# Turning the integers of an x tile in its own turn, and three smaller edits in the h phase

**Trace summary.** The page is one execution under the profiler, slowest core; times in us unless marked ns, Lnnn a source line. Parts: engine busy times, 40 slices in busy tenths (PEclk is TensorE's granted clock), DMA queues, the critical chain, the costliest instruction groups (busy, mean ns, idle before and its releaser), DMA issues.

```text
span 2046.6 us, 28351 instructions; the slowest of 8 cores (2035.8 to 2046.6 us)
## 1 busy us (share of the span) xinstructions
PE 1965.9 (96%) x9244; PEld 954.7 (47%) x9358; DVE 1359.7 (66%) x1500; ACT 1095.1 (54%) x1165; POOL 469.6 (23%) x445
## 2 busy tenths in 40 slices
PE   3778999999999999999999999999999999999998
PEld 3766444444444444444444444444444444444443
DVE  6998323224787785565663655589888876788784
ACT  3987766564444446667775646664434432344341
POOL 0003001000233333242420685282011111011101
PEclk8887789999999999999999999999999999999999
DMA  9999979995899997999997898995466758767561
GB/s 311 338 340 333 309 251 299 331 318 177 275 298 306 294 305 219 290 296 301 302 308 262 284 330 279 323 295 169 154 236 219 239 179 273 263 209 248 177 215 62
DMA packets 154445, 543.27 MB, mean 265 GB/s; under 512 B 21564, under 2 KB 66620, under 8 KB 118364
## 3 DMA queue, kind: packets, MB, share of 16 engines
q1 hardware_dynamic: 56540, 371.93, 55.5%
q0 software_dynamic: 29152, 85.63, 13.7%
q10 hardware_dynamic: 68608, 83.91, 12.0%
HBM read 445.83 MB, written 95.55 MB: 265 GB/s over the span
## 4 chain that ended last, share of the span: by engine, by line
PE 91%; DVE 3%; DMA 2%; issue 1%; ACT 1%; DVEq 1%; SPq 0%; POOLq 0%; ACTq 0%
PE ps L893 60%; PE ps L965 26%; PE ps L1029 3%; DMA stg<-w1B 1%; PE ps L815 1%; PE ps L840 1%; DVE at L1067 1%; DMA wq<-w3B 1%; DVE at L1052 1%; DVE at L1075 1%; DVE at L1061 0%; DVEq L1053 0%; PE ps L827 0%; ACT qx L1475 0%; ACT stg L1482 0%
## 5 line engine op out<-in xcount | busy, mean ns | idle before, releaser
L893 PE MATMUL ps<-qx,wq 128*128 128x512 bf16 x5518 | 1231.8, 384 | 8.4 <-DVE at L1349 1.7
L893 PEld LDWEIGHTS ps<-qx,wq 128*128 128x128 fp8e4 x5632 | 555.9, 99 | 683.4 <-issue 71.4
L1486 ACT ACTIVATE stg<-stg,th 128x2048 int16<-128x2048 f32 x131 | 259.8, 1994 | 65.8 <-DMA stg<-w2B 32.1
L1482 ACT ACTIVATE stg<-stg 128x2048 f32<-128x2048 f32 x117 | 223.0, 1911 | 56.0 <-DMA stg<-w2B 34.9
L1616 ACT ACTIVATE at<-at,th 128x512 f32<-128x512 f32 x176 | 126.1, 717 | 228.6 <-DVE at L1334 226.1
L1334 DVE TENSOR_TENSOR at<-ps,at 128x512 f32<-128x512 f32 x128 | 88.1, 689 | 229.2 <-PE ps L893 183.7
L965 PE MATMUL ps<-at,qx 128*128 128x512 fp8e4 x1056 | 235.8, 379 | 0.1
L1195 DVE TENSOR_TENSOR stg<-stg,ev 128x1536 int16<-128x1536 f32 (+1 forms) x120 | 191.7, 1622 | 36.7 <-DMA stg<-h_scr 35.6
L1349 DVE TENSOR_TENSOR at<-ps,at 128x512 f32<-128x512 f32 x176 | 120.9, 687 | 125.0 <-PE ps L893 117.8
L1318 DVE TENSOR_TENSOR ps<-ps,ha 128x512 f32<-128x512 f32 x172 | 120.4, 700 | 124.7 <-ACT ha L1517 112.4
L1517 ACT ACTIVATE ha<-at 128x512 f32<-128x512 f32 x176 | 109.4, 622 | 171.7 <-DVE at L1349 160.0
(11 more groups left out here) (177 smaller groups left out, 1982.8 us busy)
## 6 DMA issues: line engine op xcount, KB each, us to landing
stg<-w2B SPq DMA_DIRECT2D x88, 1024.0 KB, 12.4
stg<-w1B SPq DMA_DIRECT2D x83, 1024.0 KB, 13.6
stg<-w3B SPq DMA_DIRECT2D x81, 1024.0 KB, 10.6
stg<-h_scr SPq DMA_DIRECT2D x60, 768.0 KB, 6.0
h_scr<-at ACTq DMA_DIRECT2D x176, 256.0 KB, 9.7
stg<-h_scr SPq DMA_DIRECT2D x60, 640.0 KB, 5.9
at<-bc_scr POOLq DMA_DIRECT2D x64, 384.0 KB, 10.7
a_scr<-at ACTq DMA_DIRECT2D x72, 256.0 KB, 16.3
```

Of the source, the lines that this page charges most:

```text
L893: return pe.matmul(bank(u)[:], wq_s((m, hb))[:, j:j + 128], qx[:, o:o + 512], start=(c == 0), stop=(c == NCC - 1))
L1482: sc.activation(stg_s(p), stg_s(p), AF.Abs, accum_out=mcol(p)).then_inc(s_pc, 1)
L1486: sc.activation(stgi(p), stg_s(p), AF.Copy, scale=wscale(PIECES[p][1])).then_inc(s_pc, 1)
```

**Old kernel.**

| what | value |
| --- | --- |
| median of 3 runs | 2043.92 us (2036.33 to 2145.73) |
| the profiled execution's own time | 2048.17 us |
| its span, slowest core (core 4) | 2046.6 us |
| spans of the 8 cores | 2035.8 to 2046.6 us |
| PE busy | 1965.9 us (96%) |
| DVE / ACT / POOL busy | 1359.7 / 1095.1 / 469.6 us |
| mean granted TensorE clock, core 4 | 0.973 |
| chain that ended last: L893 / L965 / L815 / L840 | 60% / 26% / 1% / 1% |

**Computes.**

```python
def act_quant(x):
    scale = 127.0 / jnp.clip(jnp.max(jnp.abs(x), axis=-1, keepdims=True), EPS)
    return jnp.clip(jnp.round(x * scale), -128.0, 127.0) / scale
def weight_quant(w):
    scale = 1.0 / jnp.clip(jnp.mean(jnp.abs(w)), EPS)
    return jnp.clip(jnp.round(w * scale), -1.0, 1.0) / scale
def bitlinear(x, w):
    return jnp.einsum('bsd,hd->bsh', act_quant(x), weight_quant(w))

xn = _layernorm(feat_patch)                       # 8 x 2048 x 2048
# recurrent branch: layer norm again, in_proj to 96 channels, conv of 3,
# silu, selective scan over 2048 steps, out_proj back to 2048, + xn
s = _L0_attn_ref(xn, ...)
# feed-forward branch: w1, w3 are 5632 x 2048, w2 is 2048 x 5632
g = silu(bitlinear(silu(bitlinear(xn, w1)) * bitlinear(xn, w3), w2))
out = xn + s * g
```

**Change tried.**

- TensorE turns the integers of tile t in turn t itself (they were turned in turn t+1), between two halves of the in_proj product of tile t-2.
- ScalarE copies the turned integers out right behind the turned tile, ahead of the weight sums of that turn.
- The h chunks get a fifth slot (the buffer `ha`, made half as large again), from chunk 8 on; the first 8 chunks keep the old order.
- In the h phase two casts instead of three stand ahead of the third eviction of a block; the rest follow behind it.
- The last output unit is evaluated in two halves of 256 columns, and its halves leave through the queues of ScalarE and SyncE.

```diff
+HSLOT = [n % NHS if n < 2 * NHS else (4, 0, 1, 2, 3)[(n - 2 * NHS) % 5] for n in range(NHP)]
+HUSE = [HSLOT[:n + 1].count(HSLOT[n]) for n in range(NHP)]
+HPREV = [max([j for j in range(n) if HSLOT[j] == HSLOT[n]], default=None) for n in range(NHP)]
...
-    ha = SB("ha", (128, 2 * HB))
+    ha = SB("ha", (128, 3 * HB))
...
-            if n >= NHS:
-                sy.wait_ge(s_hv, n - NHS + 1)
+            if HPREV[n] is not None:
+                sy.wait_ge(s_hv, HPREV[n] + 1)
+            elif HSLOT[n] == 4:
+                sy.wait_ge(s_hm, NT * NHB)
...
-        for n in range(NHC * NP2 + NHS):
+        for n in range(NHC * NP2 + 5):
...
-        def in_proj(t):
+        def in_proj(t, half):
...
-            for c in range(NCC):
+            for c in range(half * NCC // 2, (half + 1) * NCC // 2):
...
-            ins.then_inc(s_ip, 1)
+            if half == 1:
+                ins.then_inc(s_ip, 1)
...
-            if t >= 1:
-                turn_q(t - 1)
             if t == 2:
...
             if t >= 2:
-                in_proj(t - 2)
-        turn_q(NT - 1)
-        in_proj(NT - 2)
-        in_proj(NT - 1)
+                in_proj(t - 2, 0)
+            turn_q(t)
+            if t >= 2:
+                in_proj(t - 2, 1)
+        for t in range(NT - 2, NT):
+            in_proj(t, 0)
+            in_proj(t, 1)
...
-        final(4 * NQD - 1)
+        w = 4 * NQD - 1
...
+        for i, s in enumerate(halves):
+            v.wait_ge(s_g, w + 1 + i)
+            v.scalar_tensor_tensor(gw[:, s], po[:, s], mr[:, t:t + 1], gw[:, s],
+                                   ALU.subtract, ALU.mult)
+        v.drain()
+        for s in halves:
+            v.tensor_tensor(x[:, s], x[:, s], gw[:, s], ALU.add).then_inc(s_ev, 1)
...
                 z_out(t - 1)
+                q_out(t - 1)
             for p in PRO[t]:
                 sum_piece(p)
-            if t >= 1:
-                q_out(t - 1)
...
             if q >= 1:
-                casts(3)
+                casts(2)
             copy_out(q, P5, ps[3], 1, 0)
...
-        silu_out(4 * NQD - 1)
...
+        for s in (slice(0, 256), slice(256, 512)):
+            sc.activation(c[:, s], ps[(NQD - 1) % 2][:, s], AF.Silu, scale=hsd[:, t:t + 1]
+                          ).then_inc(s_g, 1)
+        sc.wait_ge(s_ev, 4 * NQD)
+        sc.dma_start(out=dr["out"][t * 128:(t + 1) * 128, cb * 512:cb * 512 + 256],
+                     in_=xu(4 * NQD - 1)[:, 0:256]).then_inc(s_ol, 16)
```

More of the change, by code:

```diff
@@ L451, in build_core_program @@
     SX2 = qx8[:, 43 * k1:48 * k1 + 512].bitcast(F16).rearrange("p (k c) -> p k c", c=128)
-    hst_s = lambda n, m: stg[:, (n % NHS) * 1536:(n % NHS) * 1536 + m * 256]
-    hsi_s = lambda n, m: stg[:, (n % NHS) * 1536:(n % NHS) * 1536 + m * 128].bitcast(I16)
+    hslot = lambda n: ha[:] if HSLOT[n] == 4 else stg[:, HSLOT[n] * 1536:HSLOT[n] * 1536 + 1536]
+    hst_s = lambda n, m: hslot(n)[:, 0:m * 256]
+    hsi_s = lambda n, m: hslot(n)[:, 0:m * 128].bitcast(I16)
     outproj_sb = wq[0:D, 11 * k1:15 * k1].bitcast(F32)
@@ L533, in build_core_program @@
     s_sxm = SEM("s_sxm")
-    s_hl = [SEM(f"s_hl{i}") for i in range(NHS)]
+    s_hl = [SEM(f"s_hl{i}") for i in range(5)]
     s_hq = SEM("s_hq")
@@ L555, in build_core_program @@
     s_o = [SEM(f"s_o{i}") for i in range(NXU)]
+    s_ol = SEM("s_ol")
     NCST = 3
@@ L618, in load_h @@
             sy.dma_start(out=hst_s(n, m).rearrange("p (k c) -> p k c", c=256),
-                         in_=dr["h_scr"][P, :, k0:k0 + m, :]).then_inc(s_hl[n % NHS], 16)
+                         in_=dr["h_scr"][P, :, k0:k0 + m, :]).then_inc(s_hl[HSLOT[n]], 16)
         for t in range(NT):
@@ L649, in _ @@
         sy.dma_start(out=outproj_sb, in_=dr["outprojT"][:, 1024:2048]).then_inc(s_op, 16)
-        for n in range(NHC * NP2 + NHS, NHP):
+        for n in range(NHC * NP2 + 5, NHP):
             load_h(n)
+        w = 4 * NQD - 1
+        t, cb = final_unit(w)
+        sy.wait_ge(s_ev, w + 2)
+        sy.dma_start(out=dr["out"][t * 128:(t + 1) * 128, cb * 512 + 256:cb * 512 + 512],
+                     in_=xu(w)[:, 256:512]).then_inc(s_ol, 16)
         for i in range(NXU):
-            sy.wait_ge(s_o[i], 16 * len(range(i, 4 * NQD, NXU)))
+            sy.wait_ge(s_o[i], 16 * len(range(i, 4 * NQD - 1, NXU)))
+        sy.wait_ge(s_ol, 32)
     @blk.gpsimd
@@ L796, in _ @@
             load_x(w)
-        for w in range(4 * NQD):
+        for w in range(4 * NQD - 1):
             t, cb = final_unit(w)
@@ L807, in _ @@
     def _(pe):
-        def in_proj(t):
+        def in_proj(t, half):
             g, o = t // 4, (t % 4) * 128
[L810 to L813, removed]
-            for c in range(NCC):
+            if half == 0:
+                pe.wait_ge(s_fold, 1)
+                if t % 4 == 0 and g >= 2:
+                    pe.wait_ge(s_ipe, g - 1)
+                pe.wait_ge(s_zev, 4 * t + 4)
+            for c in range(half * NCC // 2, (half + 1) * NCC // 2):
                 ins = pe.matmul(ps[6 + g % 2][0:D, o:o + 128],
                                 inproj_sb[:, c * D:(c + 1) * D], zT(t)[:, c, :],
-                                start=(c == 0), stop=(c == NCC - 1))
-            ins.then_inc(s_ip, 1)
+                                start=(c == 0), stop=(c == NCC - 1), skip_group_check=True)
+            if half == 1:
+                ins.then_inc(s_ip, 1)
         def turn_q(t):
@@ L1192, in h_quant @@
             P = pair_of(q)
-            v.wait_ge(s_hl[n % NHS], 16 * (n // NHS + 1))
+            v.wait_ge(s_hl[HSLOT[n]], 16 * HUSE[n])
             v.wait_ge(s_row, P // 2 + 1)
@@ L1446, in _ @@
         final(4 * NQD - 2)
-        final(4 * NQD - 1)
+        w = 4 * NQD - 1
+        t, cb = final_unit(w)
+        po, x, gw = ps[4 + w % 4], xu(w), cs(w // 4, w % 4)
+        halves = (slice(0, 256), slice(256, 512))
+        v.wait_ge(s_xo[w % NXU], 16 * (w // NXU + 1))
+        v.wait_ge(s_po, w + 1)
+        v.scalar_tensor_tensor(po[:], x, r1c(t), po[:], ALU.mult, ALU.add)
+        v.drain()
[3 more added lines that the diff above has]
+                                   ALU.subtract, ALU.mult)
+        v.drain()
+        for s in halves:
+            v.tensor_tensor(x[:, s], x[:, s], gw[:, s], ALU.add).then_inc(s_ev, 1)
     @blk.scalar
@@ L1714, in _ @@
         silu_out(4 * NQD - 2)
-        silu_out(4 * NQD - 1)
+        t, cb = final_unit(4 * NQD - 1)
+        c = cs(NQD - 1, 3)
+        sc.wait_ge(s_mf, 7 * NQD)
+        for s in (slice(0, 256), slice(256, 512)):
[4 more added lines that the diff above has]
+                     in_=xu(4 * NQD - 1)[:, 0:256]).then_inc(s_ol, 16)
     blk_ctx.__exit__(None, None, None)
```

**Outcome.** About level: a run takes 0.34% less time than it did.

The changed kernel took 2034.51 us (median of 22 executions) against 2041.99 us for the kernel before, run beside it; the ratio is 0.9966, with a 95% interval of 0.9952 to 0.998, so it is about 7 us faster. Some executions of either kernel fall into a slower state, in which the cores of one die have a much lower mean clock (2 of the 22 here, at 2334.84 and 2395.17 us); ratios and counts leave them out. The cores of the changed kernel no longer agree with each other.

A forecast was written before the change was run, and what follows sets the result against it. The prediction took the DMA engines, with VectorE nearly as busy, to bound the prologue, and TensorE the rest. Savings of 1.5 us at the prologue's end and 1.5 us at the last unit sum to 3 us: 2040 us, range 2031 to 2048.

The forecast's parts named there:

- the term for TensorE's time in the products: From the prologue's end to the last output unit: TensorE hardly pauses, so no gain was counted there.
- The first product: Prologue's end: turning the last integers earlier and fewer ScalarE stalls win 1.5 us, no more than about 2.4 us.
- The last unit: End of the kernel: overlapping halves and two queues that need no GpSimd instruction save about 1.5 us.
- The fifth slot and the moved cast: H phase: they give nothing, as TensorE is busy for 499.87 of 500 us at full clock.
- The way to lose: Prologue: turning a tile's own integers waits for VectorE's cast, holding TensorE some 0.8 us in 16 turns; about 2056 us.

The follow-up runs named there:

- own turn alone: Kernel before, with TensorE turning a tile's integers in its own turn, behind the whole in_proj product of tile t-2; 2044.82 us, ratio 0.9995.
- prologue alone: Kernel before with both prologue edits (TensorE's and ScalarE's new orders), old h slots, casts and last unit; 2032.62 us, ratio 0.9946.
- halves alone: Kernel before, with in_proj of tile t-2 in two halves around the turning of tile t-1's integers, ScalarE's order unchanged; 2033.11 us, ratio 0.9954.

**Why the prediction held in its range, and missed the main term.**

**The main cause, which the prediction didn't have, is TensorE's clock.** In the kernel before, a stretch of about 160 us at a granted clock of 0.81 instead of 1.00 begins in the prologue on each of the 8 profiled cores and reaches into the w1 products, to 279 to 321 us, where TensorE bounds the kernel. From 215 to 300 us one core does 326 matmuls there instead of 389, which is 13.6 us. Its sign in executions without a profile is a core's mean clock of 0.979 or less (profiled cores of these kernels have at most that with the stretch, and 0.982 or more without it). In each of 39 executions of the kernel before, two or more cores had this sign and the slowest core was one of them; of the changed kernel two cores had it in 1 execution of 20. With in_proj cut into two halves around the turning of the integers, and all else as before, it was 1 of 8 executions, and the kernel took 2033.11 us, a ratio of 0.9954 (0.9923 to 0.9986); one of its cores began its products at 203.08 us as before and ended 16.9 us earlier. With the integers turned in their own turn but in_proj left whole it was 10 of 10, without a gain (0.9995, 0.9968 to 1.0023).

**The step that failed is the term for TensorE's time in the products, which the sum had at nothing.** The sum forecast 3 us, and about 7 us were measured; that the time fell within its range is luck, as the gain came from this term (13.6 us on one core, above). (From 2043.92 us its 3 us lead to 2040.9 us, which it put as 2040 us.) It asked only when the prologue would end, and held TensorE's time behind it to be fixed, since TensorE "hardly pauses" there. The busy share of 96% gave no sign of the clock; the slices of the page did, with 8, 8, 8, 7, 7, 8 and 9 tenths in the first seven, the last three of which (from 205 us on) lie in the dense products. The order of an engine that isn't the bottleneck was taken to matter only by its waits, but it also decided on the clock of the stage behind it.

**The first product, forecast 1.5 us earlier for want of a stall at the prologue's end: not so over the cores.** The median of the 8 cores was 202.95 us before and 202.85 us after. The forecast was read from core 4, the one core on which in_proj ended at 186.4 us; on the other seven it was 184.5 to 185.2 us. On core 4 it came true, with 2.5 us (204.82 us before, 202.29 us after). From the landing of the last piece of w1 to the mean over w1, which the first product needs, 3.3 us passed there before and 1.0 to 2.5 us on the others, so there was less to win. And the landing didn't move: the sum that waits for it starts at 195.5 to 197.6 us before and 196.1 to 198.2 us after. That the DMA engines bound the prologue was read rightly, and the one core was taken for all.

**The last unit, forecast to save 1.5 us by halves and by two other queues: right, and a little low.** From the start of the last silu to the end it took 4.6 to 4.9 us on the 8 cores instead of 6.8 to 7.0 us, so it saves 2.2 us.

**The fifth slot and the moved cast, forecast to give nothing: right as far as it was measured.** On core 4 TensorE is busy for all of the 500 us from 1500 us on, against 499.87 us before. With the h phase and the last unit changed alone the kernel took 2043.97 us, a ratio of 0.9993 (0.9964 to 1.0022).

**The way to lose, 2056 us if the turning of a tile's own integers held up TensorE: it didn't come, but a stall of a like kind lies in the other half of the edit.** With the own turn alone the first products started at 201.1 to 202.9 us, against 202.6 to 204.8 us before. But with ScalarE's copies moved ahead of the weight sums and TensorE's order left alone, the copies wait for the turnings, 34.4 us in 12 waits on one core, and the kernel took 2061.22 us.

**Why it's 7 us and not the 13.6 us and more that one core gains.** The time is that of the slowest of 8 cores, and cores without the stretch don't end together in either kernel: between 2020.2 and 2031.3 us over 24 executions of the kernel before, between 2018.2 and 2035.3 us over the 20 of the changed one (by the mean clock). Over the executions compared, the fastest core of the changed kernel ends at 2020 us and the slowest at 2032.9 us; of the kernel before it was 2022 us and 2041.2 us (medians). In the profiled execution of the changed kernel the six cores without the stretch end in the order of one wait: at about 375 us, with the DMA engines at 0.91 to 1.01 busy, TensorE waits for a block of w1 that VectorE has yet to clip, not at all on the core that ends first of the six (2020.4 us) and for 7.4 us on the one that ends last (2032.6 us), where the clock also is at 0.50 for 6.8 us. This is no rule of the full clock: in the profiles of the prologue alone and of the halves alone no core waited over 1.1 us there. And the stretch costs less where it begins earlier: with the h phase and the last unit changed alone, a core that had it from 68 to 228 us ended at 2028.6 us, one that had it from 131 to 291 us at 2042.7 us.

Two things stay open. Why two halves keep the clock up and one run doesn't, isn't shown: the rows show the same work in nearly the same time, in another order, and no run varied it further. And whether the prologue's edits alone (0.9946) are really better than the whole change (0.9966) can't be told, as the intervals overlap.

**What to carry to other kernels.**

Read the granted clock by stretches before a dense stage is priced: PE at 99% busy did 326 matmuls in 85 us, nearly all at 0.81, and 389 at 1.00. Here a reordering of TensorE's work in a stage that it doesn't bound decided on the clock of the next one, so look at the clock on all cores and in several executions, and read the end of a stage on all cores too, as one core can show slack that the others don't have. Move a copy ahead in one engine's order only together with the engine that feeds it: here the copies moved alone cost 0.8%.

**What the runs showed of the hardware.**

The granted clock took a third value, 0.81, in place of 1.00, for about 160 us whenever it came (159 to 161 us on the cores of the kernel before), beginning within 0.5 us on cores 0 and 1, 2 and 3, 4 and 5, 6 and 7, while other pairs of the same die could have it at another time or not at all. Once it had ended, all 8 cores of the kernel before went on with products at 1.00, until the last unit. The Trainium skill, in "TensorE: Matmul & The Clock Gate" (Part 1: The HAM clock gate), describes a peak-current limiter that takes a whole die to 13/16 of the clock and holds it while the load lasts. The factor, 0.8125, agrees with 0.81 here; the rest doesn't: in these traces pairs of a die differ (in the kernel with own turn alone, cores 4 and 5 had it and 6 and 7 had not), and it ends under load, as the dense products behind it run at 1.00 on all cores of the kernel before for some 1,700 us. The measurement decides for this kernel.
